# The first stage of a decoder block on one core: first weights laid over later buffers, two tiles mixed ahead of their neighbours' transposes, six normalisations on ScalarE, inverse deviations taken a step apart, output weights last

## The chip, the core and the metric

The kernel runs on one core of one Trainium2 chip. The metric is the device time in microseconds (us) of one execution, the median of several runs. The engines are TensorE (PE in the profile, PEld for its weight loads), VectorE (DVE), ScalarE (ACT), GpSimd (POOL) and SyncE (SP), which here issues all transfers. Each engine takes its own instructions strictly in the order in which they are written, and waits on semaphores.

## What is computed

A decoder block on 8 sequences of 128 tokens and width 512: a mixing layer, a cross attention with 32 query heads in 8 groups, and a gated feed-forward layer with tiled weights and low-rank additions, each on a layer-normalised input and added to the residual.

```
attn = einsum('ds,td->st', w1, w2) * sparse_mask
x = x + gelu(einsum('bds,st->bdt', layernorm(x), attn) + b2)
q = rope(layernorm(x) @ wq);  k = rope(ctx @ wk);  v = ctx @ wv
x = x + softmax(q k^T / sqrt(128) + mask) v @ wo
h = layernorm(x)
x = x + lin2(silu(lin1(h)) * lin3(h))     # lin: tiled weight + low-rank term
```

## The kernel before

A tile is one sequence b: 128 tokens on the partitions and 512 columns of `xres`. Every large product is formed of three matmuls on high and low parts of both operands (`three`, lines 258 to 260). So each operand is first copied by ScalarE to a rounded high part, and another engine subtracts that from the original for the low part: VectorE for the first weights (L946), the mixing matrix (L964) and the transposed tiles (L939), GpSimd for the streamed chunks (L1215).

Weights and context come as chunks of 128x512, 256 KB each, through a ring `stg` of four buffers. Chunks 0 to 7 are the first weights w1 and w2, 8 to 15 the transposed context, 16 to 20 wk and four wq of the first head group, 21 and 22 wv, 23 to 26 wo. SyncE loads a chunk when the chunk four before it has been subtracted.

The first stage, which is all that the change touches, goes like this. TensorE forms w1 times w2 in four steps k of 12 matmuls. VectorE multiplies it with the sparse mask (`atf`, L961), and both engines split it in four row blocks. Then there is a loop over steps b = 0 to 10 with LAG = 3. In step b TensorE transposes a normalised tile of the first norm, (1, b+2), and one of the second norm, (2, b-3), mixes tile b (12 matmuls and a bias product, L494), and from step 7 on makes the early projections 0 to 6 (`project`, `early_tiles`). ScalarE copies high parts, copies chunks and applies Gelu (L738). GpSimd adds the Gelu to the residual (L1242), raises the variance to -1/2 for the inverse deviation (`rstd`, L1223 in pairs for the first norm, L1246 for the second), subtracts chunks and adds the rotary halves (`add_rope`, L1229). VectorE takes statistics (L914 to L920), normalises into a two-tile buffer `xn` (L924), splits (L939) and multiplies projections by the rotary tables (`rope`, L985 to L988). Tiles of the second norm are statistics of x after the mixing.

The waits that matter: a transposition waits for `xn` and for the split (`tr_lo`) of the tile two transposes before. Projection t waits for its chunks (`chunk_lo`) and for the rotary step of tile t-2 (`rope_mul`). The projections on queries wait for the splits of four tiles. After the first stage come 64 attention slots, two of them written out and 48 in a hardware loop. Slot 0 begins with the first score product (L521), which needs five projected and rotated tiles. In slot 1 TensorE transposes the softmax tile of slot 0 (L532), which GpSimd has normalised (L1258) behind all its first-stage work.

The order on each engine is written by hand; the loops over b in the functions for each engine set it. In the text the inverse deviation of tile b for the second norm is called the inverse of tile b.

Of the kernel before, what the change touches and what calls it, by code (L numbers as in the profile page):

```python
# [21 lines left out]
P = 128  # L22
# [23 lines left out]
RING = 4  # L46
# [41 lines left out]
def decoder_block(nc, stream, x, mask, consts, spmask, b2, w1q, w3q, w2q, a_cols, bg_rows, bu_rows,  # L88
                  a2_cols, b2_rows, out):
    with ExitStack() as ctx:  # L90
# [15 lines left out]
        nmean = sb(ctx, "nmean", [P, B])  # L106
        shift = sb(ctx, "shift", [P, B])
# [23 lines left out]
        stg = sb(r2, "stg", [P, RING, 512])  # L131
        cT_h = sb(r2, "cT_h", [P, KC, TOK], F32R)
# [92 lines left out]
        in_stg = [sem(f"in_stg{r}") for r in range(RING)]  # L225
        chunk_hi, chunk_lo, wlo = sem("chunk_hi"), sem("chunk_lo"), sem("wlo")
        agg, vepd, powd, xnd = sem("agg"), sem("vepd"), sem("powd"), sem("xnd")
# [42 lines left out]
        def chunk_dst(c):  # L270

            if c < CH_A:
                hi, lo = (w2_h, w2_l) if c % 2 else (w1_h, w1_l)
                return hi[:, c // 2], lo[:, c // 2]
            if c < CH0:
# [11 lines left out]
        def chunk_src(c):  # L287

            src = stg[:, c % RING, :]
            if c >= CH0 and place_of(c)[1][0] == "v":  # L290
                return src.rearrange("p (k c) -> p k c", k=KC)
            return src
# [15 lines left out]
        turns_a = [(1, 0), (1, 1)]  # L308
        for b in range(B + LAG):
            turns_a += [(1, b + 2)] * (b + 2 < B) + [(2, b - LAG)] * (b >= LAG)  # L310
# [3 lines left out]
        early_tiles = {B - 1: [0], B: [1, 2], B + 1: [3, 4], B + 2: [5, 6]}  # L314
        PRE = 4

        def early_chunks(b):

            rest, steps = CH0 + CH_EVEN - CH_A - PRE, B + LAG - 1
            return range(CH_A + PRE + rest * min(b, steps) // steps,  # L320
                         CH_A + PRE + rest * min(b + 1, steps) // steps)
# [45 lines left out]
        def _(sp):  # L367
            def load_chunk(c, turn=None, src=None):
                if c >= RING:

                    if c - RING < CH_A:
                        sp.wait_ge(wlo, c - RING + 1)
                    else:
                        sp.wait_ge(chunk_lo, at(c - RING - CH_A + 1, RING, turn))
                sp.dma_start(stg[:, c % RING, :], stream[c] if src is None else src)\
                  .then_inc(in_stg[c % RING], 16)
# [3 lines left out]
            sp.dma_start(cst[:], consts).then_inc(in_cst, 16)  # L380
            for b in range(2):
                sp.dma_start(xres[:, b, :], x[b]).then_inc(in_x[b], 16)
            for c in range(RING, CH_A):
                load_chunk(c)
            sp.dma_start(b2_raw[:], b2).then_inc(in_b2, 16)
            for b in range(2, 4):
                sp.dma_start(xres[:, b, :], x[b]).then_inc(in_x[b], 16)
            sp.dma_start(spm[:], spmask.rearrange("(m p) t -> p m t", p=P)).then_inc(in_spm, 16)
            for b in range(4, B):
                sp.dma_start(xres[:, b, :], x[b]).then_inc(in_x[b], 16)  # L390
            sp.dma_start(maskq[:], mask.rearrange("b q k -> q b k")).then_inc(in_mask, 16)
            for c in range(CH_A, 4 * RING):
                load_chunk(c)
            with sp.Fori(0, (NCH - 4 * RING) // RING) as turn:
                for r in range(RING):
                    place = sp.snap(turn * RING + (4 * RING + r))
                    load_chunk(4 * RING + r, turn, stream[bass.ds(place, 1)].rearrange("a p n -> (a p) n"))
# [27 lines left out]
        def _(pe):  # L425
# [5 lines left out]
            for k in range(KC):  # L431
# [9 lines left out]
            def transpose_a(norm, b):  # L441
                i = place_a[norm, b]
                pe.wait_ge(xnd, i + 1)
# [7 lines left out]
            def project(t, turn):  # L451

                half, e = t // TE, t % TE
                g = half // 2

                pe.wait_ge(chunk_lo, at(first_chunk(g) + e - CH_A + 1, CPT, turn))
# [13 lines left out]

            pe.wait_ge(in_cst, 16)
            transpose_a(1, 0)
            transpose_a(1, 1)


            for b in range(B + LAG):
                if 0 < b and b + 2 < B:
                    transpose_a(1, b + 2)
                if b >= LAG:
                    transpose_a(2, b - LAG)  # L480
                if b < B:
                    pe.wait_ge(tr_lo, place_a[1, b] + 1)
                    if b >= 2:
                        pe.wait_ge(gel, b - 1)
                    cols = slice(b * S, (b + 1) * S)
                    for k in range(KC):
                        if b == 0:
                            pe.wait_ge(at_lod, k + 1)
                        three(pe, ps[:, 6 + b % 2, :], xT_h[:, k, cols], xT_l[:, k, cols],
                              at_h[:, k, :], at_l[:, k, :], k == 0, False)  # L490
                    if b == 0:
                        pe.wait_ge(b2_lo, 1)
                        pe.wait_ge(b2_rest, 1)
                    pe.matmul(ps[:, 6 + b % 2, :], ones[:], b2_s[:], start=False, stop=True)\  # L494
                      .then_inc(ymm, 1)
                if b == 0:
                    transpose_a(1, 2)
# [4 lines left out]
            def transpose_c(b):  # L502
                pe.wait_ge(xnd, len(turns_a) + b + 1)
# [916 lines left out]
```

## Time and profile before

| | |
|---|---|
| median of 3 runs | 723.83 us (723.80 to 723.88) |
| the profiled execution | 723.44 us, of which the span is 721.7 us |
| PE busy | 701.8 us, 97% |
| DVE, ACT, POOL busy | 491.2, 308.9, 353.5 us |
| granted TensorE clock | full in all slices of the span |

A row of the timeline gives the start, the duration, the engine, the line, the operation with output and input, and in brackets the idle time before it and what ended it. Matmuls overlap, so the distance of two starts is what they cost, not their duration. POOL's durations are rough, and there too the distance of starts is used.

### The profile page before, as it was taken

How to read it: one execution, taken by the hardware profiler on the slowest of the kernel's cores; microseconds unless marked ns; L12 is line 12 of the kernel's file. 1: busy time of each engine (PE TensorE's matmuls, PEld its weight loads, DVE VectorE, ACT ScalarE, POOL GpSimd, SP SyncE). 2: the span in 40 equal slices, each digit the busy share in tenths (PEclk: the TensorE clock that was granted, in tenths of full speed). 3: DMA queues.
4: the chain of work that ended last, by engine and by line, in shares of the span. 5: the costliest groups of instructions: out<-in, count | busy, mean ns of one | idle time of the engine just before them, and what ended most of it. 6: DMA issues, size and time to landing. Idle time of an engine off the chain costs nothing. (4 is left out here: it accounts for less than half of the span.)

```text
span 721.7 us, 11824 instructions
## 1 busy us (share of the span) xinstructions
PE 701.8 (97%) x3634; PEld 583.6 (81%) x3634; DVE 491.2 (68%) x1294; ACT 308.9 (43%) x917; POOL 353.5 (49%) x300
## 2 busy tenths in 40 slices
PE   8689999999999999999999999999999999999997
PEld 7577888888888888888888888888888887766675
DVE  6977766666666566667666666676666567679956
ACT  5642334343544342434343434343444335975431
POOL 1698534353546243536452425464434243577633
PEclk9999999999999999999999999999999999999999
DMA  8523111111111010101110111021101007000011
GB/s 302 177 87 89 45 31 30 31 44 30 45 45 44 30 29 30 44 29 44 44 53 21 29 30 44 29 52 47 48 16 30 1 1 199 1 1 1 0 59 58
DMA packets 19774, 35.50 MB, mean 49 GB/s; under 512 B 2651, under 2 KB 3931, under 8 KB 19731
## 3 DMA queue, kind: packets, MB, share of 16 engines
q1 hardware_dynamic: 19731, 35.01, 16.2%
q8 instruction: 17, 0.28, 0.2%
q14 instruction: 26, 0.21, 0.1%
HBM read 32.91 MB, written 2.10 MB: 49 GB/s over the span
## 5 line engine op out<-in xcount | busy, mean ns | idle before, releaser
L1258 POOL TENSOR_TENSOR pr<-pr,rc 128x512 f32<-128x512 f32 x64 | 66.6, 1041 | 293.9 <-DVE rc L1082 293.9
L764 ACT CAST pT_h<-ps 128x512 fp32r<-128x512 f32 x64 | 37.5, 585 | 240.9 <-PE ps L532 240.9
L1034 DVE TENSOR_TENSOR pT_l<-ps,pT_h 128x512 fp32r<-128x512 f32 x64 | 44.2, 691 | 104.7 <-ACT pT_h L764 104.6
L258 PE MATMUL ps<-wo_h,o_h 128*128 128x512 f32 x256 | 106.5, 416 | 1.2 <-DVE o_l L1046 1.0
L1229 POOL TENSOR_TENSOR qr<-qr,rot 128x512 f32<-128x512 f32 x80 | 102.6, 1290 | 9.9 <-DVE rot L988 9.9
L258 PE MATMUL ps<-xT_h,wq_h 128*128 128x512 f32 x256 | 104.1, 407 | 0.8 <-DVE rot L988 0.7
L804 ACT ACTIVATE pr<-pr,nmx 128x128 f32<-128x128 f32 x256 | 99.8, 393 | 11.8 <-DVE nmx L1063 11.8
L260 PE MATMUL ps<-xT_h,wq_l 128*128 128x512 f32 x256 | 100.4, 392 | 0.0
L260 PE MATMUL ps<-wo_h,o_l 128*128 128x512 f32 x256 | 100.2, 391 | 0.0
L259 PE MATMUL ps<-wo_l,o_h 128*128 128x512 f32 x256 | 100.2, 391 | 0.0
L259 PE MATMUL ps<-xT_l,wq_h 128*128 128x512 f32 x256 | 99.7, 389 | 0.0
L521 PEld LDWEIGHTS ps<-qr 128*128 128x128 f32 x512 | 66.9, 191 | 5.2
L521 PE MATMUL ps<-qr 128*128 128x128 f32 x512 | 67.4, 274 | 0.0
L985 DVE TENSOR_TENSOR qr<-ps,cst 128x512 f32<-128x512 f32 x80 | 55.3, 691 | 14.2 <-PE ps L260 13.1
L1063 DVE CUSTOM_DVE_ANT_0 pr<-ps,maskq 128x128 f32<-128x128 f32 x256 | 58.6, 285 | 2.9 <-issue 2.9
L258 PEld LDWEIGHTS ps<-wo_h,o_h 128*128 128x128 f32 x256 | 48.2, 188 | 11.3 <-DVE o_l L1046 2.6
L260 PEld LDWEIGHTS ps<-wo_h,o_l 128*128 128x128 f32 x256 | 48.0, 188 | 11.1
L260 PEld LDWEIGHTS ps<-xT_h,wq_l 128*128 128x128 f32 x256 | 48.0, 188 | 10.5
L258 PEld LDWEIGHTS ps<-xT_h,wq_h 128*128 128x128 f32 x256 | 48.2, 188 | 10.0 <-issue 1.8
L987 DVE TENSOR_TENSOR rot<-ps,cst 64x512 f32<-64x512 f32 x80 | 55.4, 693 | 1.1
L988 DVE TENSOR_TENSOR rot<-ps,cst 64x512 f32<-64x512 f32 x80 | 54.7, 684 | 1.1
L259 PEld LDWEIGHTS ps<-xT_l,wq_h 128*128 128x128 f32 x256 | 48.3, 189 | 8.5
(156 smaller groups left out, 1514.1 us busy)
## 6 DMA issues: line engine op xcount, KB each, us to landing
stg<-in_stream SPq DMA_DIRECT2D x96, 256.0 KB, 2.7
xres<-in_x SPq DMA_DIRECT2D x8, 256.0 KB, 7.2
out<-ost SPq DMA_DIRECT2D x7, 256.0 KB, 2.0
spm<-in_spmask SPq DMA_DIRECT2D x1, 1024.0 KB, 8.2
g_raw<-in_w1q SPq DMA_DIRECT2D x1, 688.0 KB, 4.6
g_raw<-in_w3q SPq DMA_DIRECT2D x1, 688.0 KB, 7.8
bg_raw<-in_bg_rows SPq DMA_DIRECT2D x1, 516.0 KB, 8.7
bu_raw<-in_bu_rows SPq DMA_DIRECT2D x1, 516.0 KB, 11.2
```

What stands on the lines that cost most here:

```text
L258: pe.matmul(dst, a_hi, b_hi, start=first, stop=False)
L259: pe.matmul(dst, a_hi, b_lo, start=False, stop=False)
L260: return pe.matmul(dst, a_lo, b_hi, start=False, stop=last)
L521: mm = pe.matmul(scores[:, n % 2, h, :], qr[:, n // 4 % 2, 1 + h, cols], qr[:, n // 4 % 2, 0, cols], start=True, stop=True)
L804: last = act.activation(pr[:, n % 2, h, :], pr[:, n % 2, h, :], ACT.Exp, bias=nmx[:, n % 2, h:h + 1], scale=-1.0, accum_out=rs[:, n % 2, h ...
L985: dve.tensor_tensor(qr[:, half % 2, e, :].rearrange("p (b s) -> p b s", b=4), src, table(0, DK, cosT), ALU.mult)
L987: dve.tensor_tensor(dst[0:h], src[h:DK], table(h, DK, sinT), ALU.mult)
L988: dve.tensor_tensor(dst[h:DK], src[0:h], table(0, h, sinT), ALU.mult).then_inc(rope_mul, 1)
L1034: dve.tensor_tensor(pT_l[:], ps[:, 4, :], f(pT_h[:]), ALU.subtract).then_inc(pT_lod, 1)
L1063: last = dve.tensor_tensor_reduce(pr[:, n % 2, h, :], scores[:, n % 2, h, :], maskq[:, b, :], -1.0, HIGHEST, ALU.add, ALU.min, nmx[:, n % ...
L1229: pool.tensor_tensor(qr[:, half % 2, e, :], qr[:, half % 2, e, :], rot[:, t % 2, :], ALU.add)\
L1258: pool.tensor_tensor(pr[:, n % 2], pr[:, n % 2], rc[:, n % 2, :].rearrange("p (h a) -> p h a", a=1) .to_broadcast([P, HG, P]), ALU.mult).t ...
```

## The change

In the order of the stage:

- Chunks 4 to 7 go to a buffer of their own, `first_w`, which lies where `cT_h` comes later. They are issued without a wait, the constants and two x tiles after chunk 5. The sparse mask is issued before x tile 3.
- The eight transposes of tiles 0 and 1 stand before the last step of the weight product. Tiles 0 and 1 are mixed together, row block by row block. Mixed tiles go to four banks of PSUM instead of two. In the steps from 3 on the mixing of tile b stands ahead of the two transposes of the step.
- Tiles 2 to 7 of the first norm are normalised by ScalarE, as scale times x plus a shift; VectorE keeps the first two and all of the second norm, and computes the negated mean for six tiles.
- GpSimd takes inverses one by one. That of tile b for the second norm stands in step b+3, the step of its normalisation and transposition, ahead of the residual; before, it stood in step b+1.
- Chunks are reordered: context of the first half, wk and wq, context of the second half, wv, wo. The four of wo come last in the stage. Projections 0 to 4 stand in steps 6, 7, 8, 9, 9 instead of 7, 8, 8, 9, 9; 5 and 6 stay in step 10.

The core of the diff, with lines that differ only in counting left out:

```diff
+        first_w = sb(r3, "first_w", [P, CH_A - RING, 512])
...
-        early_tiles = {B - 1: [0], B: [1, 2], B + 1: [3, 4], B + 2: [5, 6]}
+        early_tiles = {6: [0], 7: [1], 8: [2], 9: [3, 4], 10: [5, 6]}
+        chunks_by = {0: 0, 1: 1, 2: 2, 3: 3, 4: 4, 5: 6, 6: 9, 7: 11, 8: 13, 9: 15, 10: 15, 11: CH_CTX + CH_EVEN}
...
+            for k in range(KC - 1):
+                weight_product(k)
             pe.wait_ge(in_cst, 16)
             transpose_a(1, 0)
             transpose_a(1, 1)
+            weight_product(KC - 1)
+            for k in range(KC):
+                pe.wait_ge(at_lod, k + 1)
+                for b in range(2):
+                    if k == 0:
+                        pe.wait_ge(tr_lo, place_a[1, b] + 1)
+                    mix(b, k)
+                if k == 1:
+                    transpose_a(1, 2)
...
+            for b in range(3, B + LAG):
+                if b < B:
+                    mix_all(b)
+                if b + 2 < B:
                     transpose_a(1, b + 2)
+                transpose_a(2, b - LAG)
                 for t in early_tiles.get(b, []):
                     project(t, None)
...
+            def norm_a(b):
+                i = place_a[1, b]
+                act.wait_ge(powd, powers(0, b))
+                act.wait_ge(tr, i - 1)
+                apply_norm(xn[:, i % 2, :], 0, b).then_inc(xn_act, 1)
...
+            for b in range(2, B + LAG + 1):
+                if b + 3 < B:
+                    stats_x(b + 3)
+                if LAG <= b < B + LAG:
                     norm_a(2, b - LAG)
+                if b + 1 < B:
+                    split_a(1, b + 1)
+                if b - 1 >= LAG:
+                    split_a(2, b - 1 - LAG)
+                for t in early_tiles.get(b - 1, []):
+                    rope(t, None)
+                if b - 2 < B:
+                    dve.wait_ge(x1d, b - 1)
+                    norm_stats(1, b - 2)
...
+            for b in range(2, B + LAG + 1):
+                if LAG <= b < B + LAG:
+                    inverse(1, b - LAG)
+                if b - 1 < B:
+                    residual(b - 1)
+                if b + 3 < B:
+                    inverse(0, b + 3)
+                for t in early_tiles.get(b - 1, []):
+                    add_rope(t, None)
                 for c in early_chunks(b):
                     chunk(c)
```

GpSimd near the end of the stage, before: `rstd` is an inverse, `xres` a residual, `qr` a rotary addition, the others subtractions of chunks.

```order
L1246 TENSOR_TENSOR rstd<-vep,cst 128x1
L1215 TENSOR_TENSOR wv_l<-stg,wv_h 128x4x128
L1242 TENSOR_TENSOR xres<-xres,yb 128x512
L1246 TENSOR_TENSOR rstd<-vep,cst 128x1
L1215 TENSOR_TENSOR wv_l<-stg,wv_h 128x4x128
L1215 TENSOR_TENSOR wo_l<-stg,wo_h 128x512
L1229 TENSOR_TENSOR qr<-qr,rot 128x512
L1246 TENSOR_TENSOR rstd<-vep,cst 128x1
L1215 TENSOR_TENSOR wo_l<-stg,wo_h 128x512
L1229 TENSOR_TENSOR qr<-qr,rot 128x512 x2
```

Now, from the inverse of tile 5 to the first softmax normalisation (`pr`):

```order
L1334 TENSOR_TENSOR rstd<-vep,cst 128x1
L1340 TENSOR_TENSOR xres<-xres,yb 128x512
L1345 TENSOR_TENSOR qr<-qr,rot 128x512
L1326 TENSOR_TENSOR cT_l<-stg,cT_h 128x512 x2
L1334 TENSOR_TENSOR rstd<-vep,cst 128x1
L1345 TENSOR_TENSOR qr<-qr,rot 128x512
L1326 TENSOR_TENSOR wv_l<-stg,wv_h 128x4x128 x2
L1334 TENSOR_TENSOR rstd<-vep,cst 128x1
L1345 TENSOR_TENSOR qr<-qr,rot 128x512 x4
L1326 TENSOR_TENSOR wo_l<-stg,wo_h 128x512 x4
L1373 TENSOR_TENSOR pr<-pr,rc 128x512
```

The inverses of the last tiles stand between rotary additions and subtractions now, where one rotary addition stood before the last inverse; and the four of `wo_l` stand together behind the last rotary addition of the stage.

VectorE at the same place, before: `xn` is a normalisation, `xT_l` a split, the pair `qr` and `rot` a rotary step, `stats` to `vep` statistics.

```order
L985 TENSOR_TENSOR qr<-ps,cst 128x512
L987 TENSOR_TENSOR rot<-ps,cst 64x512
L988 TENSOR_TENSOR rot<-ps,cst 64x512
L939 TENSOR_TENSOR xT_l<-ps,xT_h 128x4x128
L914 BN_STATS stats<-xres 128x6
L916 BN_AGGR mv<-stats 128x2
L920 TENSOR_SCALAR vep<-mv 128x1
L924 TENSOR_SCALAR xn<-xres,mv,rstd 128x512
L985 TENSOR_TENSOR qr<-ps,cst 128x512
```

And now, steps 9 and the beginning of 10:

```order
L1037 TENSOR_SCALAR xn<-xres,mv,rstd 128x512
L1044 TENSOR_TENSOR xT_l<-ps,xT_h 128x4x128
L1106 TENSOR_TENSOR qr<-ps,cst 128x512
L1108 TENSOR_TENSOR rot<-ps,cst 64x512
L1109 TENSOR_TENSOR rot<-ps,cst 64x512
L1022 BN_STATS stats<-xres 128x6
L1024 BN_AGGR mv<-stats 128x2
L1028 TENSOR_SCALAR vep<-mv 128x1
L1037 TENSOR_SCALAR xn<-xres,mv,rstd 128x512
L1044 TENSOR_TENSOR xT_l<-ps,xT_h 128x4x128
```

In both the rotary step follows a normalisation. Before, its inverse had been taken two steps earlier; now it is the one at the head of the same step on GpSimd.

## Rows read from the trace of the kernel before

**Rows 1.** Busy time by stretch: PE, PEld, DVE, ACT, POOL, clock, DMA, GB/s
```profile
10.00:20.00 10.00, 8.61 (x41) 6.67 (x39) 9.12 (x20) 6.22 (x12) 2.21 (x2) 1.00 1.00 322
...
30.00:40.00 10.00, 7.65 (x40) 6.25 (x41) 8.66 (x18) 5.37 (x10) 10.00 (x10) 1.00 0.36 112
...
120.00:700.00 580.00, 575.12 (x3016) 481.79 (x3015) 388.01 (x1074) 250.19 (x784) 275.64 (x229) 1.00 0.13 36
```

**Rows 2.** Waits of PE up to 110 us: total us, times, longest
```profile
PE ps L447 <- DVE xn L924: 4.8, 5, 1.9
PE ps L258 <- DVE xT_l L939: 3.0, 1, 3.0
...
PE ps L258 <- ACT w_h L695: 0.6, 1, 0.6
```

**Rows 3.** Timeline of PE: start, duration, instruction
```profile
36.83 0.48 PE L258 MATMUL ps<-at_h,xT_h 128*128 128x512 f32 x1
...
49.26 0.66 PE L447 MATMUL ps<-cst,xn 128*128 128x128 f32 x4
49.67 0.48 PE L258 MATMUL ps<-at_h,xT_h 128*128 128x512 f32 x1
...
52.49 0.39 PE L494 MATMUL ps<-b_s,ones 128*128 128x512 f32 x1
...
59.70 0.60 PE L447 MATMUL ps<-cst,xn 128*128 128x128 f32 x4
...
76.67 0.47 PE L258 MATMUL ps<-xT_h,wq_h 128*128 128x512 f32 x1 [0.28 <-DVE rot L988]
...
79.51 1.05 PE L521 MATMUL ps<-qr 128*128 128x128 f32 x8
...
88.23 0.60 PE L532 MATMUL ps<-cst,pr 128*128 128x128 f32 x4
```

**Rows 4.** Timeline of ACT: a Gelu, and a normalisation of the last stage
```profile
49.41 0.60 ACT L738 ACTIVATE yb<-ps 128x512 f32<-128x512 f32 x1 [1.38 <-PE ps L494]
...
620.39 0.29 ACT L749 ACTIVATE shift<-nmean,rstd 128x1 f32<-128x1 f32 x1 [0.58 <-POOL rstd L1274]
620.72 0.82 ACT L756 ACTIVATE xn<-xres,shift,rstd 128x512 f32<-128x512 f32 x1
```

**Rows 5.** Timeline of POOL
```profile
50.09 1.30 POOL L1242 TENSOR_TENSOR xres<-xres,yb 128x512 f32<-128x512 f32 x1 [1.51 <-ACT yb L738]
51.34 0.55 POOL L1246 TENSOR_TENSOR rstd<-vep,cst 128x1 f32<-128x1 f32 x1
...
69.66 1.29 POOL L1229 TENSOR_TENSOR qr<-qr,rot 128x512 f32<-128x512 f32 x1 [2.09 <-DVE rot L988]
...
81.88 1.28 POOL L1229 TENSOR_TENSOR qr<-qr,rot 128x512 f32<-128x512 f32 x1 [1.87 <-DVE rot L988]
84.75 1.04 POOL L1258 TENSOR_TENSOR pr<-pr,rc 128x512 f32<-128x512 f32 x1 [1.58 <-DVE rc L1082]
```

**Rows 6.** Timeline of DVE
```profile
17.81 2.48 DVE L961 TENSOR_TENSOR atf<-ps,spm 128x512 f32<-128x512 f32 x4 [0.54 <-DMA spm<-in_spmask]
...
62.63 0.68 DVE L914 BATCH_NORM_STATS2 stats<-xres 128x6 f32<-128x512 f32 x1
...
63.65 0.55 DVE L924 TENSOR_SCALAR xn<-xres,mv,rstd 128x512 f32<-128x512 f32 x1
64.11 0.69 DVE L985 TENSOR_TENSOR qr<-ps,cst 128x512 f32<-128x512 f32 x1
...
65.52 0.68 DVE L988 TENSOR_TENSOR rot<-ps,cst 64x512 f32<-64x512 f32 x1
...
69.61 1.62 DVE L924 TENSOR_SCALAR xn<-xres,mv,rstd 128x512 f32<-128x512 f32 x1
```

**Rows 7.** Groups of POOL instructions up to 80 us: busy us, mean ns
```profile
L1215 POOL TENSOR_TENSOR cT_l<-stg,cT_h 128x512 fp32r<-128x512 f32 x8 | 10.6, 1350 | 5.9 <-ACT cT_h L695 5.9
...
L1246 POOL TENSOR_TENSOR rstd<-vep,cst 128x1 f32<-128x1 f32 x8 | 5.0, 626 | 0.4 <-DVE vep L920 0.4
```

More of the change, by code:

```diff
@@ L385, in _ @@
[L385 to L390, printed above, removed]
+                sp.dma_start(chunk_src(c), stream[c]).then_inc(in_w[c - RING], 16)
+                if c == RING + 1:
+                    sp.dma_start(cst[:], consts).then_inc(in_cst, 16)
+                    load_x(0)
+                    load_x(1)
@@ L391, in _ @@
+            sp.dma_start(b2_raw[:], b2).then_inc(in_b2, 16)
+            load_x(2)
+            sp.dma_start(spm[:], spmask.rearrange("(m p) t -> p m t", p=P)).then_inc(in_spm, 16)
+            for b in range(3, 6):
+                load_x(b)
+            for c in range(CH_A, CH_A + RING):
+                load_chunk(c)
+                if c < CH_A + 2:
+                    load_x(c - CH_A + 6)
             sp.dma_start(maskq[:], mask.rearrange("b q k -> q b k")).then_inc(in_mask, 16)
-            for c in range(CH_A, 4 * RING):
+            for c in range(CH_A + RING, 6 * RING):
@@ L393, in _ @@
                 load_chunk(c)
-            with sp.Fori(0, (NCH - 4 * RING) // RING) as turn:
+            with sp.Fori(0, (NCH - 6 * RING) // RING) as turn:
                 for r in range(RING):
-                    place = sp.snap(turn * RING + (4 * RING + r))
-                    load_chunk(4 * RING + r, turn, stream[bass.ds(place, 1)].rearrange("a p n -> (a p) n"))
+                    place = sp.snap(turn * RING + (6 * RING + r))
+                    load_chunk(6 * RING + r, turn, stream[bass.ds(place, 1)].rearrange("a p n -> (a p) n"))
@@ L429, in _, with weight_product @@
                 pe.matmul(ps[:, 7, 0:P], idle[:], idle[:], start=True, stop=True)
-            for k in range(KC):
+            def weight_product(k):
                 pe.wait_ge(chunk_hi, 2 * k + 2)
@@ L469, in project, with mix, mix_bias, mix_all @@
                 mm.then_inc(tile_mm, 1)
+            def mix(b, k):
+                cols = slice(b * S, (b + 1) * S)
+                three(pe, ps[:, y_bank[b % 4], :], xT_h[:, k, cols], xT_l[:, k, cols],
+                      at_h[:, k, :], at_l[:, k, :], k == 0, False)
+            def mix_bias(b):
+                pe.matmul(ps[:, y_bank[b % 4], :], ones[:], b2_s[:], start=False, stop=True).then_inc(ymm, 1)
+            def mix_all(b):
+                pe.wait_ge(tr_lo, place_a[1, b] + 1)
+                if b >= 4:
+                    pe.wait_ge(gel, b - 3)
+                for k in range(KC):
+                    mix(b, k)
+                mix_bias(b)
+            for k in range(KC - 1):
+                weight_product(k)
             pe.wait_ge(in_cst, 16)
@@ L473, in _ @@
             transpose_a(1, 1)
-            for b in range(B + LAG):
-                if 0 < b and b + 2 < B:
-                    transpose_a(1, b + 2)
[L479 to L497, printed above, removed]
+            weight_product(KC - 1)
+            for k in range(KC):
+                pe.wait_ge(at_lod, k + 1)
+                for b in range(2):
+                    if k == 0:
+                        pe.wait_ge(tr_lo, place_a[1, b] + 1)
+                    mix(b, k)
+                if k == 1:
+                    transpose_a(1, 2)
+            transpose_a(1, 3)
+            pe.wait_ge(b2_lo, 1)
+            pe.wait_ge(b2_rest, 1)
+            mix_bias(0)
+            mix_bias(1)
+            mix_all(2)
+            transpose_a(1, 4)
+            for b in range(3, B + LAG):
+                if b < B:
+                    mix_all(b)
+                if b + 2 < B:
+                    transpose_a(1, b + 2)
+                transpose_a(2, b - LAG)
                 for t in early_tiles.get(b, []):
@@ L712, in _, with split_at @@
                .then_inc(b2_rest, 1)
-            for m in range(KC):
+            def split_at(m):
                 act.wait_ge(attd, m + 1)
@@ L755, in norm_c @@
                     act.wait_ge(tile_mm, TE * 2 * KV)
[L756 to L757 removed]
+                apply_norm(xn3[:, b % 2, :], 2, b).then_inc(xn_act, 1)
             def split_p(m, turn):
@@ L909, in norm_stats @@
             def norm_stats(norm, b):
-                i = norm * B + b
+                i = place_s[norm, b]
                 if i >= 2:
```

258 lines of the change are left out of this document (142 added, 116 removed).

## The prediction

> **What bounds the kernel now.** I read first the busy time by stretch [rows 1]. From 120 to 700 us TensorE is busy 575.12 of 580 us, and the change touches nothing there, so whatever happens before the first scores moves the end by the same amount. The part in question ends when TensorE starts the first score product, at 79.51 us [rows 3]. Inside it there is slack, but not on every engine: from 30 to 40 us GpSimd is busy all 10.00 us and VectorE 8.66, TensorE 7.65 [rows 1]. The waits of TensorE up to 110 us come next [rows 2]: 4.8 us in five waits for a normalised tile of VectorE, 3.0 us for the first low part xT_l, 0.6 us for a first weight. Last I read the order within a step on GpSimd and VectorE, with the rows for what each operation takes.
>
> Units, all start to start. Twelve matmuls of 512 columns take 2.82 us (49.67 to 52.49 [rows 3]), so 0.23 each; one tile's mixing is 13 of them, 2.95; one projection 12, 2.73; one group of four transposes 0.41 (49.26 to 49.67 [rows 3]). On GpSimd a residual addition is 1.25 (50.09 to 51.34), and I take the same for a subtraction and a rotary addition (1.28 to 1.30 us long); an inverse deviation is 0.55 long and I take 0.52 between starts [rows 5]. On VectorE a statistics chain is 1.02 (62.63 to 63.65 [rows 6]) with 1.17 to GpSimd's inverse, 1.1 with the added negation, a split 0.61 (four operations like it take 2.48 at 17.81 [rows 6]), a rotary step 2.1 (64.11 to the end of its third part at 66.20 [rows 6]), and with the handover to GpSimd 2.18.
>
> **One price needs care: VectorE's normalisation.** Alone it takes 0.55 us (at 63.65 [rows 6]). The one at 69.61 took 1.62 and ended at 71.23, 0.28 after the end (70.95) of the GpSimd addition that had started at 69.66 [rows 5, 6]. So a normalisation that meets a 128x512 GpSimd operation waits until it has finished. In the changed order GpSimd goes from the inverse straight into a residual addition, 0.52 after the inverse starts, and VectorE can start only about 0.60 after; so it ends at 0.52+1.29+0.28 = 2.09, and VectorE goes on at 2.02, instead of 1.10 when GpSimd is idle. The Trainium skill, SBUF — State Buffer, section "Who interferes with whom", says that the one of the two that issues first keeps the shared ports for its whole instruction. By it the remaining normalisations hang on a race of 0.08 us, and with VectorE the winner the time is rival B's, 726.9; the trace follows the rule only loosely, since at 69.61 the recorded start was the earlier one and it still waited.
>
> **Part by part, up to the mixing.**
> - First weights overlaid: chunks 4 and 5 no longer wait for a ring slot. The 0.6 us wait and what follows it go. Eight transposes (0.8) are put before the last weight product, where they stood behind it. So the product ends about when it did, near 18, with the transposes done and its first block ready near 16.4, before the mask is.
> - The sparse mask is issued ahead of one x tile of 256 KB, 0.8 us at the 322 GB/s of this stretch [rows 1]. Before, VectorE used it at 17.81 as it landed [rows 6]; now I expect 17.0. From there VectorE runs, 0.6 each: products 0 and 1, 0.2 of waiting, low part 0, split of tile 1, product 2, low part 1, product 3, low part 2, statistics of tile 3 (1.1), low part 3, started at 23.1. TensorE mixes tiles 0 and 1 row by row behind it and ends both at 26.4; tile 2 follows at 26.45, tile 3 at 29.85. This is the gain, about 7 us of lead at tile 3.
> - Six normalisations on ScalarE: 0.29 for the shift and 0.82 for the tile, 1.15 from first start to end [rows 4]. ScalarE has room; they leave VectorE. Their price on the path is nothing while each is asked for a step ahead, which it is.
> - The inverse deviations: before, the inverse of tile t for the second norm stands a step after its mixing, two steps ahead of use. Now it stands at the head of the step in which VectorE normalises and TensorE transposes, and the first norm's inverses come singly from tile 2 on, where they came in pairs.
>
> **GpSimd's queue sets the pace.** Its run starts with the residual of tile 0 at 27.3 (bias product done 26.4, Gelu at 26.7, the addition 50.09-49.41 = 0.68 after [rows 4, 5]). Two residuals, an inverse and a subtraction bring it to the first inverse of the second norm at 31.6. In steps 3 to 5 two rows compete. GpSimd's is 3.54, 3.54 and 4.27 long (inverse, residual, inverse, subtraction; in step 5 inverse, residual, two subtractions). VectorE's, from one inverse to the next statistics, is 2.02+0.61+1.17 = 3.80 in step 3 and, with a second split, 4.41 in steps 4 and 5. So the inverses follow at 35.4, 39.8 and 44.2, and after an inverse, a residual and three subtractions, 5.52, the one for tile 4 starts at **49.7**. TensorE, with 47.25 reached if it never waited (from 29.85: four mixings, seven transposes, one projection) and 2.9 us of waits for splits that stand behind blocked normalisations, ends the first projection at 50.1; before, with one more mixing and transpose, it was there at 59.70 [rows 3], so the lead is 59.70-50.1-3.4 = 6.2 us.
>
> **Then a closed loop begins, which is the step that decides.** In steps 7 to 10 each engine's row is: GpSimd inverse, (residual), rotary addition, two subtractions; VectorE normalise, split, rotary, statistics. The rotary stands behind the normalisation on VectorE, the next inverse behind the rotary addition and the subtractions on GpSimd. One turn costs 2.02+0.61+2.18+3x1.25 = 8.56 with a residual in it (steps 7, 8), and 0.60+0.50+0.61+2.18+3.75 = 7.64 without (step 9). TensorE has 6.1, 3.1 and 5.9 us of work in these steps. Nothing of the sort exists before, where the inverses stand early. Inverses start at 49.7, 58.3, 66.9, 74.5. TensorE waits some 4.2, 4.5, 1.8 and 2.3 us, the last for the rotary of tile 3: projection 5 at 74.5+0.60+0.50+0.61+2.17 = 78.4, projection 6 (behind rotary 4, 2.1, and the split of tile 7, 0.65) at 81.15, where it was 76.67; the first scores 2.84 later at 84.0 against 79.51 [rows 3]. **Loss 4.5.**
>
> **Output weights last.** Four subtractions now stand between the last early rotary addition and the first softmax normalisation. The addition starts 81.88-76.67 = 5.21 after projection 6 [rows 3, 5]; plus 1.25, four subtractions 5.0, the normalisation 1.04 [rows 5] and a handover gives 12.55. TensorE wants that tile 88.23-76.67 = 11.56 after projection 6 [rows 3]. Before, GpSimd did it at 84.75 with over 2 us to spare. **Loss 1.0 to 1.4, taken 1.2.** ScalarE's casts for it are cheap there, and the slot after finds GpSimd caught up.
>
> **Sum.** 4.5+1.2 = 5.7. Against the profiled execution's 723.44 that is 729.1; the median of the runs is 723.83, 0.4 above it: **729.5**.
>
> **Bounds.** Low: mask at 16.4 (-0.6), all normalisations win their race (-2.6, rival B), output weights 0.9 instead of 1.2: 723.83+2.2 = 726.0. High: mask as late as before (+0.8); subtractions at their mean of 1.35 and inverses at 0.63, as the groups have them [rows 7], which are 0.05 to 0.1 more between starts over 23 and 10 operations: +2; 0.3 more on the output weights; handovers 0.5: 733.1. I take 725.5 to 733.5.
>
> **Rivals.**
> - A, the forecast, 728 to 731.5. Chance 0.52.
> - B, the loop, but VectorE's normalisations win their races: each turn of steps 7 and 8 is 0.94 shorter and the earlier steps give 0.7 of waiting back: 5.7-2.6 = 3.1, 726.9. For it: 0.08 us is little, and the records place starts no better; against: the normalisation at 69.61 [rows 6]. Chance 0.20.
> - C, late mask and slow GpSimd operations, 731.5 to 733.5. Chance 0.15.
> - D, the other side: the lead is kept. This holds if the GpSimd work of steps 7 to 10 hides behind TensorE, from a turn below 5.9 us. Then from tile 7's mixing at 50.1 TensorE has 2.95+4x0.41+6x2.73 = 21.0 of work, scores at 71.1: 8.4 gained, 1.2 lost to the output weights: 716.6. A milder form removes only the 4.8 us of waits for VectorE's tile [rows 2]: 719.0. For it: TensorE's largest waits are exactly these. Against: a turn has three 128x512 GpSimd operations and 2.8 of VectorE in series, which is in the code and in the rows. Chance 0.08. The Trainium skill, Perfetto Trace Analysis, section "Optimizing Scalar/DVE Operations", says that offloading from a saturated VectorE to ScalarE can help; it would make the milder form, and here the row that speaks against it is that GpSimd, not VectorE, is full at 30 to 40 us.
> - E, the two cancel within 1.4 us, which needs the inverse for tile 4 by 45.5: chance 0.05.
>
> A measurement tells 0.2% (1.4 us) from no change. Faster: D, 0.08. Same: E, 0.05. Slower: A, B, C, 0.87. The range holds A, B and C, 0.87.
>
> **What the profile after would show.** Tile 3's mixing near 29.9 (before 36.83 [rows 3]) and tile 7's near 50; GpSimd without gaps from 27 to 50; inverses of the second norm 7.5 to 8.6 apart at the end, with GpSimd idle between each and the rotary addition; TensorE waiting over 10 us for VectorE in the last three transposes and projection 5; first scores near 84; a wait of about 1.2 for pr. Wrong would be: scores before 79.5, or the last inverses less than 6.5 us apart.

## The result, and the profile after

The changed kernel takes **731.85 us** (median of 4 runs, 730.24 to 732.71) against 723.82 of the kernel before beside it: ratio 1.011, 95% interval 1.0097 to 1.0123. It is slower by 8 us. The profiled execution took 730.24 us, with a span of 728.5 against 721.7, so it explains 6.8 us. It was the quickest of the four.

TensorE's waits up to 115 us, in us in total, number, longest, as in [rows 2]:

```profile
PE ps L500 <- DVE xn L1037: 7.4, 4, 3.9
PE ps L263 <- DVE rot L1109: 2.0, 1, 2.0
PE ps L500 <- DVE xT_l L1044: 1.6, 4, 1.0
...
PE ps L605 <- POOL pr L1373: 0.8, 1, 0.8
```

The lines have moved: transposes are L500, the three products L263 to L265, VectorE's normalisation L1037. The 3.0 us wait for the first low part has gone; a wait of 1.1 us for the first block of the mixing matrix stands there. The wait for a normalised tile has grown from 4.8 to 7.4 us, 7.1 of it in three waits at the end of the stage. The wait for a rotary step is 2.0 us at one place, where it was 0.9 in three. The four short waits of the transposes for a split and the wait for pr are new.

TensorE's timeline: mixing of tile 3, second-norm transposes of tiles 5, 6 and 7, projections 5 and 6, first scores, first softmax tile, as in [rows 3]:

```profile
30.04 0.48 PE L263 MATMUL ps<-at_h,xT_h 128*128 128x512 f32 x1
...
60.73 1.12 PE L500 MATMUL ps<-cst,xn 128*128 128x128 f32 x4 [3.92 <-DVE xn L1037]
...
68.23 0.66 PE L500 MATMUL ps<-cst,xn 128*128 128x128 f32 x4 [1.76 <-DVE xn L1037]
...
75.79 0.66 PE L500 MATMUL ps<-cst,xn 128*128 128x128 f32 x4 [1.43 <-DVE xn L1037]
...
78.48 0.47 PE L263 MATMUL ps<-cT_h,wk_h 128*128 128x512 f32 x1 [2.04 <-DVE rot L1109]
...
82.90 0.39 PE L263 MATMUL ps<-xT_h,wq_h 128*128 128x512 f32 x1
...
85.67 1.05 PE L594 MATMUL ps<-qr 128*128 128x128 f32 x8
...
95.37 0.66 PE L605 MATMUL ps<-cst,pr 128*128 128x128 f32 x4 [0.82 <-POOL pr L1373]
```

Tile 3 is mixed 6.8 us earlier than before (30.04 against 36.83). The first scores come 6.16 us later (85.67 against 79.51). So 13 us are lost in between. With 0.82 for the softmax tile that is 6.98, within 0.2 of the span.

GpSimd's timeline, as in [rows 5], from the inverse of tile 4:

```profile
50.14 0.55 POOL L1334 TENSOR_TENSOR rstd<-vep,cst 128x1 f32<-128x1 f32 x1
50.65 1.29 POOL L1340 TENSOR_TENSOR xres<-xres,yb 128x512 f32<-128x512 f32 x1
54.90 1.30 POOL L1345 TENSOR_TENSOR qr<-qr,rot 128x512 f32<-128x512 f32 x1 [2.96 <-DVE rot L1109]
56.16 2.49 POOL L1326 TENSOR_TENSOR cT_l<-stg,cT_h 128x512 fp32r<-128x512 f32 x2
58.62 0.54 POOL L1334 TENSOR_TENSOR rstd<-vep,cst 128x1 f32<-128x1 f32 x1
...
67.04 0.55 POOL L1334 TENSOR_TENSOR rstd<-vep,cst 128x1 f32<-128x1 f32 x1
...
74.60 0.55 POOL L1334 TENSOR_TENSOR rstd<-vep,cst 128x1 f32<-128x1 f32 x1
```

This is the closed loop: inverses 8.48, 8.42 and 7.56 us apart. GpSimd is idle for some 3 us ahead of each rotary addition, waiting for VectorE, and VectorE is idle for 3.2 us ahead of the normalisations at 59.20 and 67.63, waiting for GpSimd's inverse.

VectorE's timeline: normalisations with a GpSimd residual at work (the first two), and without (the last):

```profile
50.72 1.50 DVE L1037 TENSOR_SCALAR xn<-xres,mv,rstd 128x512 f32<-128x512 f32 x1 [1.97 <-POOL rstd L1334]
...
59.20 1.48 DVE L1037 TENSOR_SCALAR xn<-xres,mv,rstd 128x512 f32<-128x512 f32 x1 [3.24 <-POOL rstd L1334]
...
67.63 0.55 DVE L1037 TENSOR_SCALAR xn<-xres,mv,rstd 128x512 f32<-128x512 f32 x1 [3.22 <-POOL rstd L1334]
```

The first ends at 52.22, 0.28 after the end (51.94) of the residual that started at 50.65.

One thing stands in the windows of 2 us that no row of before prepared for. Columns as in [rows 1], the granted clock third from the end:

```profile
60.00:62.00 2.00, 1.27 (x5) 1.25 (x6) 1.99 (x4) 0.12 (x1) 0.39 (x1) 0.50 0.34 131
62.00:64.00 2.00, 2.00 (x6) 1.54 (x5) 1.96 (x3) 1.50 (x3) 0.65 (x1) 0.50 0.00 0
...
72.00:74.00 2.00, 2.00 (x11) 1.62 (x9) 0.00 (x0) 0.00 (x0) 2.00 (x3) 1.00 0.00 0
...
80.00:82.00 2.00, 2.00 (x6) 1.63 (x5) 1.15 (x2) 0.64 (x2) 1.28 (x1) 0.50 0.00 0
```

After the wait of 3.92 us, and again after 1.43 and 2.04, TensorE ran at the lower of its two levels, 1.2 GHz instead of 2.4: 6 matmuls in 2 us instead of 11. Projection 5 took 82.90-78.48 = 4.42 us instead of the 2.73 of the prediction's units.

### The profile page after: what moved, and what is told of

It is laid out like the page before. It is cut to its first block and busy times, and to the rows that moved or that the text cites. A ratio compares the mean times of both kernels' runs of the same rounds, so it can differ in the third digit from the quotient of the medians.

```text
span 728.5 us, 11810 instructions
## 1 busy us (share of the span) xinstructions
PE 704.6 (97%) x3634; PEld 585.3 (80%) x3634; DVE 489.2 (67%) x1294; ACT 314.6 (43%) x929; POOL 352.6 (48%) x303
## 5 line engine op out<-in xcount | busy, mean ns | idle before, releaser
L1145 DVE TENSOR_TENSOR pT_l<-ps,pT_h 128x512 fp32r<-128x512 f32 x64 | 44.2, 691 | 104.2 <-ACT pT_h L872 104.1
L263 PE MATMUL ps<-wo_h,o_h 128*128 128x512 f32 x256 | 106.6, 416 | 1.2 <-DVE o_l L1157 1.0
L263 PE MATMUL ps<-xT_h,wq_h 128*128 128x512 f32 x256 | 104.9, 410 | 0.0
L265 PE MATMUL ps<-xT_h,wq_l 128*128 128x512 f32 x256 | 100.9, 394 | 0.0
L265 PE MATMUL ps<-wo_h,o_l 128*128 128x512 f32 x256 | 100.5, 392 | 0.0
L265 PEld LDWEIGHTS ps<-wo_h,o_l 128*128 128x128 f32 x256 | 48.0, 188 | 11.2
L265 PEld LDWEIGHTS ps<-xT_h,wq_l 128*128 128x128 f32 x256 | 48.5, 189 | 10.6
L263 PEld LDWEIGHTS ps<-wo_h,o_h 128*128 128x128 f32 x256 | 48.1, 188 | 10.9 <-DVE o_l L1157 2.6
L263 PEld LDWEIGHTS ps<-xT_h,wq_h 128*128 128x128 f32 x256 | 49.0, 191 | 8.5
```

Source lines behind the costliest of these rows:

```text
L263: pe.matmul(dst, a_hi, b_hi, start=first, stop=False)
L265: return pe.matmul(dst, a_lo, b_hi, start=False, stop=last)
L1145: dve.tensor_tensor(pT_l[:], ps[:, 4, :], f(pT_h[:]), ALU.subtract).then_inc(pT_lod, 1)
```

## Experiments

Each run is a kernel of its own; ratios are against the kernel before, timed on the same chip. Unless said otherwise the edit is made to the changed kernel. The theories are the prediction's closed loop and its four subtractions ahead of pr, and the clock, which the profile after brought up. One thing moves by itself between the profiled executions: ScalarE casts the last but one first weight when its transfer has landed, at 11.50 in the changed kernel and between 10.58 and 11.98 in the runs below, and the stage behind it shifts roughly along. Shifts of the first scores by less than 1 us are read with that in mind.

**1. The inverse a step earlier.** In GpSimd's function, with the list of turns to match:

```diff
-                if LAG <= b < B + LAG:
-                    inverse(1, b - LAG)
                 if b - 1 < B:
                     residual(b - 1)
                 if b + 3 < B:
                     inverse(0, b + 3)
                 for t in early_tiles.get(b - 1, []):
                     add_rope(t, None)
+                if b - 2 < B:
+                    inverse(1, b - 2)
                 for c in early_chunks(b):
                     chunk(c)
```

> Only GpSimd's order is changed: the inverse deviation of tile b for the second norm stands behind the rotary addition of step b+2 and ahead of its subtractions, no longer at the head of step b+3. Theory 1, the closed loop: the turns of steps 7 to 9 fall from 8.5, 8.4 and 7.6 us to about 6, the rotary step of tile 0 no longer waits, projection 5 starts near 70 instead of 78.5 and the first scores come near 75 instead of 85.7; the time falls by about 10 us, to 721 to 723, below the kernel before. Theory 2, the loss is VectorE blocked by GpSimd's long operations: the normalisations still meet one, so at most 1 to 2 us are gained, 730. Theory 3, GpSimd has simply too much work before the first scores: its amount is unchanged, so the time stays near 731.

Measured: **721.64 us**, ratio 0.9964 (0.9953 to 0.9975), 10.2 us below the changed kernel and 2 below the one before. GpSimd's timeline:

```profile
54.31 0.56 POOL L1334 TENSOR_TENSOR rstd<-vep,cst 128x1 f32<-128x1 f32 x1
...
60.31 0.55 POOL L1334 TENSOR_TENSOR rstd<-vep,cst 128x1 f32<-128x1 f32 x1
...
66.28 0.56 POOL L1334 TENSOR_TENSOR rstd<-vep,cst 128x1 f32<-128x1 f32 x1
```

These are the inverses of tiles 5 to 7, behind rotary additions. The turn is 6.0 us instead of 8.4, projection 5 starts at 71.12 instead of 78.48, 7.4 us earlier, and the first scores come at 76.77, 8.9 us earlier. The other 1.5 us is the clock, as projections 5 and 6 run at full pace here. The clock fell in this run too, to 0.50 from 64 to 66 us behind a wait of 2.58 us, but there projection 5 had to wait for its rotary step afterwards all the same. The place of one short instruction in each turn cost 9 us in the profile and 10 in the medians: more than the whole loss, so the other parts together gain.

**2. Output weights a step earlier.**

```diff
-        chunks_by = {..., 9: 15, 10: 15, 11: CH_CTX + CH_EVEN}
+        chunks_by = {..., 9: 15, 10: CH_CTX + CH_EVEN, 11: CH_CTX + CH_EVEN}
```

> Only the four chunks of output weights move on ScalarE and GpSimd, from step 11 to the end of step 10, ahead of the last two rotary additions. If they cost what was said, TensorE's wait for the first softmax tile (0.8 us in the profile after, 1.0 with the restart) goes and the time falls by 1.0 us, with the first scores where they are. Rival: the wait is hidden by something else next to it, and the time stays.

Measured: 729.61 us, ratio 1.0081 (1.0064 to 1.0097). The wait for pr is gone: the transposes start at 94.04, 8.72 after the scores at 85.32. The profiled span falls by 1.3 us: 0.8 is the wait and 0.35 the first scores, which come earlier with the first weight, cast at 11.10. The medians differ by 2.2, but the two kernels were timed beside different runs, and their intervals touch at 1.0097. The size of this term stays between 0.8 and 2.

**3. TensorE kept busy while it waits.** Products of a tile of zeros into an idle bank:

```diff
+                for i in range({8: 19, 9: 8, 10: 6}.get(b, 0)):
+                    pe.matmul(ps[:, 6, 0:P], idle[:], idle[:], start=True, stop=True)
                 transpose_a(2, b - LAG)
+                for i in range({10: 9}.get(b, 0)):
+                    pe.matmul(ps[:, 6, 0:P], idle[:], idle[:], start=True, stop=True)
```

> TensorE's long waits in steps 8 to 10 are filled with products of a zero tile into a free bank: 19 before the transposes of tile 5, 8 before those of tile 6, 6 before those of tile 7, 9 before projection 5, some 0.2 us each, shorter in sum than each wait. In the profile after the granted clock fell to half in 58 to 66 us and again in 79.5 to 82.7 us, and projection 5 took 4.4 us instead of 2.7. Theory 1, the clock follows the waits: it stays full, projection 5 takes 2.7, first scores near 84.0, 1.7 us gained in the profile, and the runs lie closer together than the 2.5 us they did, near 729.5. Theory 2, the clock fell for another reason: nothing changes.

Measured: 729.45 us, ratio 1.008 (1.0063 to 1.0097). The windows of 2 us:

```profile
60.00:62.00 2.00, 2.00 (x14) 1.75 (x13) 1.97 (x4) 1.27 (x3) 0.00 (x0) 1.00 0.01 3
...
70.00:72.00 2.00, 2.00 (x6) 1.52 (x5) 1.05 (x4) 0.00 (x0) 1.90 (x2) 0.53 0.03 8
...
80.00:82.00 2.00, 2.00 (x10) 1.68 (x9) 0.64 (x2) 1.19 (x2) 1.06 (x1) 1.00 0.00 0
```

The last nine products and the start of projection 5:

```profile
76.82 2.17 PE L574 MATMUL ps<-idle 128*128 128x128 f32 x18
78.75 0.48 PE L263 MATMUL ps<-cT_h,wk_h 128*128 128x512 f32 x1
```

Where the waits were filled, the clock stayed full, and projection 5 took 2.82 us (78.75 to 81.57) instead of 4.42. Ahead of tile 6's transposes (67.48) the eight products left 2.27 us of the wait open, and behind it alone the clock fell. So here the fall follows the waits, and it had cost 1.6 us on projection 5.

The first scores came at 84.29, near the 84.0 of the sum without a clock term, but that is in part luck. The whole stage ran 0.8 us earlier here (the inverse of tile 4 at 49.36 instead of 50.14, the first weight cast at 10.80). Against that, the nine products outlasted the wait: the rotary step that projection 5 needs ended at 77.55, and it started 1.0 us later than it could. Nor do the runs lie closer together, as theory 1 expected: they span 2.1 us (728.77 to 730.88), against 2.5.

**4. Both edits, 1 and 2.**

> Both: the inverses early as in the first kernel and the output weights in step 10 as in the second. If they are separate, 1 us less than the first kernel, 720 to 722, which is 2 to 4 us below the kernel before; if GpSimd's amount of work is what counts next, the same as the first.

Measured: 721.63 us, ratio 0.9967 (0.9956 to 0.9978), the same as run 1. The wait for pr is gone, but the first scores come at 78.31 instead of 76.77. TensorE's timeline shows why, transposes of tile 6, those of tile 7, projection 5:

```profile
62.49 0.66 PE L500 MATMUL ps<-cst,xn 128*128 128x128 f32 x4 [2.56 <-DVE xn L1037]
...
68.50 0.66 PE L500 MATMUL ps<-cst,xn 128*128 128x128 f32 x4
71.19 0.55 PE L263 MATMUL ps<-cT_h,wk_h 128*128 128x512 f32 x1 [2.03 <-DVE rot L1109]
```

The start of projection 5 is the same (71.12 in run 1), but it takes 4.4 us here, at half clock (0.50 from 72 to 74 us): the gain was given back. Up to tile 6's transposes the two runs are alike, with waits of 2.58 and 2.56 us ahead of them. In run 1 the clock fell behind that wait, here it did not (1.00 from 62 to 68 us); it fell behind the next wait instead, 2.03 us, where the work was on the path.

**5. Both edits, with filling**: 5, 11 and 9 products ahead of the transposes of tiles 5 and 6 and of projection 5.

> The run with both edits (inverse a step earlier, output weights a step earlier), plus products of a tile of zeros that fill TensorE's waits: 5 ahead of the transposes of tile 5, 11 ahead of tile 6, 9 ahead of projection 5. Theory 1 (the gain of the earlier output weights was given back because TensorE's clock fell after the waits of 2.6 and 2.0 us): full clock from 50 to 80 us, first scores near 76.8 instead of 78.31, 1.5 us faster than that run, 720.1 in the median. Theory 2 (the fill costs the queue what it takes, or the clock falls anyway): first scores at 78.3 or later, 721.6 or more.

Measured: **723.29 us**, ratio 0.9993 (0.9984 to 1.0002). The stage did what theory 1 says: full clock everywhere, first scores at 76.60, of which 0.6 us is an earlier start of the stage (projection 5 at 70.62). But from there to the end it took 644.4 us, where run 4 took 641.6. In the attention slots TensorE stood idle for nothing that the trace shows:

```profile
231.68 1.15 PE L598 MATMUL ps<-qr 128*128 128x128 f32 x8 [0.72 <-issue]
...
375.81 1.15 PE L598 MATMUL ps<-qr 128*128 128x128 f32 x8 [0.99 <-issue]
...
380.01 0.63 PE L609 MATMUL ps<-cst,pr 128*128 128x128 f32 x4 [0.30 <-issue]
```

These 2.0 us are most of the 2.8. Run 9 looks into them.

**6. Statistics ahead of the rotary step.** Run 4, and on both engines of the loop:

```diff
+                if b - 2 < B:
+                    dve.wait_ge(x1d, b - 1)
+                    norm_stats(1, b - 2)
                 for t in early_tiles.get(b - 1, []):
                     rope(t, None)
-                if b - 2 < B:
-                    dve.wait_ge(x1d, b - 1)
-                    norm_stats(1, b - 2)
...
+                if b - 2 < B:
+                    inverse(1, b - 2)
                 for t in early_tiles.get(b - 1, []):
                     add_rope(t, None)
-                if b - 2 < B:
-                    inverse(1, b - 2)
```

> Again both edits, and in each step VectorE takes the statistics of the mixed tile ahead of the rotary step, and GpSimd its inverse ahead of the rotary addition. Theory 1 (a turn is long because statistics, inverse, rotary step and addition stand in one chain over two engines): the chain is cut, each engine's own row remains, GpSimd 5.5 us and VectorE 5.3; inverses of the second norm near 53.2, 58.9 and 63.1 instead of 54.4, 60.4 and 66.4, first scores near 73.5 instead of 78.3, and 716 to 718 in the median, depending on how long the clock stays down after a wait of some 2.7 us ahead of tile 6. Theory 2 (what remains is GpSimd's amount of work, not the chain): the inverses stay 6.0 us apart, scores at 77 or later, 721 to 722.

Measured: **719.69 us**, ratio 0.9941 (0.9927 to 0.9955). The inverses come at 53.34, 59.02 and 63.43, as expected: 5.7 and 4.4 apart, so the chain is cut. The first scores came at 76.64, not 73.5. Projection 5 started at 69.12, 0.15 after the rotary step that it waits for. Between it and projection 6 TensorE shows a new wait.

```profile
73.79 0.47 PE L263 MATMUL ps<-xT_h,wq_h 128*128 128x512 f32 x1 [1.67 <-POOL wo_l L1326]
```

The wait is put down to the subtraction of an output weight, which this projection doesn't need. What it also needs is the split of tile 7, and ScalarE's timeline has its first half late:

```profile
70.35 0.62 ACT L773 CAST wo_h<-stg 128x512 fp32r<-128x512 f32 x1 [3.45 <-DMA stg<-in_stream]
71.86 0.62 ACT L773 CAST wo_h<-stg 128x512 fp32r<-128x512 f32 x1 [0.89 <-DMA stg<-in_stream]
72.39 0.58 ACT L799 CAST xT_h<-ps 128x512 fp32r<-128x512 f32 x1
```

**7. The mask behind x tile 3**, as before, in the changed kernel.

> The changed kernel, with the sparse mask (1 MB) issued behind x tile 3 (256 KB), as it was before, instead of ahead of it. Theory 1 (the mask is what the mask product waits for when it comes later, and all of the stage hangs on it): the mask product starts near 17.9 instead of 17.20, GpSimd's first residual near 28.3 instead of 27.62, first scores near 86.3, 0.7 us slower than the changed kernel, 732.5. Theory 2 (the mask lands early enough either way): 17.20 as before, within 0.3 us of the changed kernel.

Measured: 730.38 us, ratio 1.0094 (1.0079 to 1.011). Theory 1 falls. VectorE's mask product started at 16.37, not later, right behind the split of tile 0 in its queue:

```profile
16.37 1.28 DVE L1052 TENSOR_TENSOR atf<-ps,spm 128x512 f32<-128x512 f32 x2
```

That the whole stage runs 0.8 us earlier here need be no effect of the edit: ScalarE's cast of the last but one first weight came at 10.63 instead of 11.50, when its transfer landed, and its queue goes on from there without a gap of note to the high part of tile 0. In run 3, with the mask where the changed kernel has it, that cast came at 10.80 and the mask product at 16.44.

**8. Two of four output weights earlier.** Run 6 with

```diff
-        chunks_by = {..., 9: 15, 10: CH_CTX + CH_EVEN, 11: CH_CTX + CH_EVEN}
+        chunks_by = {..., 9: 15, 10: 17, 11: CH_CTX + CH_EVEN}
```

> The run with the statistics ahead of the rotary step, but only two of the four chunks of output weights a step earlier instead of all four. There projection 6 started at 73.79, 1.67 us late: the high part of tile 7, which its low part needs, stood in ScalarE's queue behind the casts of the last two of these chunks, which waited for their transfers (3.45 us of idle ahead of the cast at 70.35). Theory 1 (that queue is the cause): the high part of tile 7 near 69.8 instead of 72.39, projection 6 near 72.0, first scores near 74.8 instead of 76.64, no wait for pr, 717.9 in the median. Theory 2 (projection 6 waits for the subtraction of a chunk, as the row of waits names it): no change, 719.7, or a new wait for pr of up to 0.8 us.

Measured: **718.33 us**, ratio 0.9919 (0.9905 to 0.9932), the best of all: 13.5 us below the changed kernel, 5.6 below the one before. ScalarE's timeline:

```profile
66.59 0.62 ACT L773 CAST wo_h<-stg 128x512 fp32r<-128x512 f32 x1 [0.84 <-DMA stg<-in_stream]
68.64 0.59 ACT L799 CAST xT_h<-ps 128x512 fp32r<-128x512 f32 x1 [1.43 <-PE ps L500]
70.64 0.62 ACT L773 CAST wo_h<-stg 128x512 fp32r<-128x512 f32 x1 [1.41 <-DMA stg<-in_stream]
```

The high part is made at 68.64, as soon as TensorE has transposed. Projection 6 starts at 72.22 without a wait, the first scores come at 75.07 and pr is there in time (83.79). So a cast waiting for its transfer was the cause in run 6, not the named subtraction. The clock is not what differs: in run 6 it was 0.50 from 62 to 64 us and here 1.00, but projection 5 waits for its rotary step in both and starts no earlier here (69.42 against 69.12).

**9. Run 5, padded:** 17 products of 8 columns behind the last weight product, so that 42 are added in all, as in run 3.

> The run with both edits and 25 filling products, plus 17 products of 8 columns right behind the last weight product, where TensorE waits for the first low part anyway, so that 42 products are added in all, as in the first run with filling. In the run with 25 the first scores came at 76.60, as expected, but in the attention slots TensorE stood idle three times, 0.72, 0.99 and 0.30 us, for nothing that the trace shows, which no other run has. Theory 1 (the idle times hang on where the attention loop lies in TensorE's instruction stream, not on the work): none of them with 42 added, first scores within 0.3 of 76.6, 720.9 in the median. Theory 2 (they come from the filling itself or from the earlier start): the same idle times again, 723.3.

Measured: 724.52 us, ratio 1.0007 (0.9994 to 1.0021). None of the idle times of run 5 is there, and from the first scores (80.82) to the end it takes 641.6 us again. So they do not come from the filling itself. They may hang on how many instructions stand ahead of the loop, since runs with 0 and 42 added lack them and the one with 25 has them. But the stage also came 4.2 us later here, so that is not isolated, and how it would work is open. The time, expected at 720.9, was missed for another reason, in TensorE's timeline:

```profile
18.14 3.85 PE L549 MATMUL ps<-idle 128*128 128x8 f32 x34
21.85 0.59 PE L263 MATMUL ps<-at_h,xT_h 128*128 128x512 f32 x1
```

And the window behind them:

```profile
22.00:24.00 2.00, 2.00 (x6) 1.50 (x7) 1.90 (x6) 0.00 (x0) 0.92 (x1) 0.52 0.45 117
```

I had taken products of 8 columns for nearly free. They took 3.85 us, 0.11 from one record to the next, as those of 128 columns do in run 3, and right behind them the granted clock was 0.52 (22 to 24 us), though TensorE had not waited ahead of them. The first mixing moved by 3.2 us (21.85 against 18.61 in run 5) and the first scores by 4.2.

**10. Transposes ahead of the mixing again** in the changed kernel, from step 3 on.

```diff
-                if b < B:
-                    mix_all(b)
                 if b + 2 < B:
                     transpose_a(1, b + 2)
                 transpose_a(2, b - LAG)
+                if b < B:
+                    mix_all(b)
```

> The changed kernel with one of its parts undone: in the steps from 3 on the two transposes stand ahead of the mixing again, everything else as changed. Theory 1 (the mixing is what feeds GpSimd's residuals, and behind a transposition it waits for a normalisation that is blocked for 1.5 us): tile 3 is mixed from near 35.3 instead of 30.04, its residual comes near 39.5 instead of 36.2, and each later step of 3 to 6 loses up to 1 us; the inverse of tile 4 comes near 53 instead of 50.14, first scores near 88.7 instead of 85.67, 3 us slower than the changed kernel, near 734.5. Theory 2 (the residual has a step of slack, since the inverse at the head of the next step is that of an older tile): the inverse of tile 4 within 0.7 us of 50.14, and no change in time.

Measured: **739.81 us**, ratio 1.0223 (1.0196 to 1.025), 8 us slower than the changed kernel. The direction is theory 1's, the size is not. TensorE's timeline has the reason, the ends of the mixings of tiles 3, 4 and 5 and the transposes between them:

```profile
39.31 0.40 PE L531 MATMUL ps<-b_s,ones 128*128 128x512 f32 x1
42.40 1.09 PE L500 MATMUL ps<-cst,xn 128*128 128x128 f32 x8 [2.69 <-ACT xn L814]
...
46.08 0.39 PE L531 MATMUL ps<-b_s,ones 128*128 128x512 f32 x1
49.16 1.09 PE L500 MATMUL ps<-cst,xn 128*128 128x128 f32 x8 [2.69 <-ACT xn L814]
...
52.84 0.39 PE L531 MATMUL ps<-b_s,ones 128*128 128x512 f32 x1
```

And the largest of TensorE's waits, as in [rows 2]:

```profile
PE ps L500 <- ACT xn L814: 7.1, 3, 2.7
```

A turn is 6.76 us. ScalarE has the Gelu of the mixed tile ahead of its normalisation, and the transposes of the next step wait for that normalisation: mixing, Gelu, normalisation, transposes, mixing, in one circle. With the mixing first the steps of tiles 4 to 6 are 4.4 us long. So with this order on ScalarE a normalisation there is free only while the mixing stands ahead of the transposes.

## Why the prediction was right, point by point

The forecast was case A, 729.5 us, and the time is 731.85, inside the range. The sign and the main mechanism held; one term was missing. By its number alone the median lies just above case A's 731.5, in the band of case C. But C's causes did not come: the mask product started at 17.20, near the 17.0 of the forecast, and GpSimd's inverses came within 0.5 us of the forecast. The profiled execution took 730.24 us against a forecast of 729.1 for it: 1.7 more for the clock, 0.4 less for the output weights, and 0.2 less in the rest.

- **The mixing starts early** (tile 3 at 29.85, tile 7 at 50.1): measured 30.04 and 50.52. Right. But the reason given for 17.0, the landing of the mask, was wrong: run 7 moved the mask with no loss. The product waited for VectorE's queue, and that for ScalarE's, which rides on the last first weights.
- **ScalarE's normalisations cost nothing on the path**: true in this order, and only in it, which the prediction did not see: the mixing ahead of the transposes is what makes it true (run 10). The Trainium skill, Perfetto Trace Analysis, section "Optimizing Scalar/DVE Operations", says that offloading from a saturated VectorE may make sense. The trace of the changed kernel agrees, as TensorE never waits for these normalisations; in run 10 it doesn't bear that out, as they are TensorE's largest wait there, 7.1 us.
- **GpSimd's queue sets the pace to the inverse of tile 4** (35.4, 39.8, 44.2, 49.7): measured 35.64, 40.00, 44.44, 50.14. Right.
- **The closed loop** (8.56, 8.56, 7.64): measured 8.48, 8.42, 7.56. Projection 5 at 78.4: measured 78.48. Right, and run 1 shows that the place of the inverse is the cause.
- **Blocked normalisations**: all those that met a residual ended 0.28 to 0.30 after it; rival B, 726.9, falls. The residual's record starts first there (50.65 against 50.72). By the rule of the Trainium skill, SBUF — State Buffer, section "Who interferes with whom", that the first to issue keeps the ports, VectorE should lose, and the trace agrees there. Recorded starts this close don't decide it: at 69.61 in the kernel before, and at 64.75 in run 6 (a rotary addition at 64.79), the normalisation's record is the earlier one, and it still took 1.62 and 1.63 us.
- **Projection 5 to projection 6 in 2.75 us** (78.4 to 81.15) is the step that failed. It took 4.42, at half clock. The sum had no term for the clock, although it forecast waits of 4.5 us; the one long wait of before, 3.0 us [rows 2], was followed by full clock, and I took that for the rule. **1.7 us** in the profiled execution. The other three runs are up to 2.5 us longer than it, which the forecast's 0.4 between profiled execution and median did not cover. What makes that difference is open: two of them have the same mean clock as the profiled one, 0.993, and filling the waits did not bring the runs closer together (run 3). The clock also explains most of why the wait ahead of tile 6 was 1.76 instead of 4.5: projection 2 filled it, at half speed. At full clock, in run 3, 4.2 us lie between that projection and the transposes. So TensorE's four last waits add up to 9.2 us, where the forecast had over 10.
- **Output weights last, 1.2**: measured 0.82 in the profile, and its removal gave between 0.8 and 2.
- **Rival D** (716.6 or 719.0, the lead is kept) was refuted for this kernel, but it names what the stage could give. Run 8 gets to 718.33 once the turn is below TensorE's own work.

In sum: 4.5 for the loop and the lead together, 1.7 for the clock and 0.8 for the output weights make 7.0 of the 6.8 profiled.

## What to carry to other kernels

Where two engines work for each other, write down one turn as a circle: each wait, its releaser, and what stands ahead of that in its queue. The place of one 0.5 us instruction in each turn was worth 9 to 10 us, more than the 6.8 us of lead that the rest of the change had won by tile 3. Price a wait of TensorE with a second end, at which the work behind it runs at half clock, if that work is on the path: it cost 1.6 us on projection 5, and nothing in run 1, where the slowed projections had a wait behind them. And when a row names a releaser that the waiting instruction doesn't need, look for the other semaphore it waits on.

## What the runs showed of the hardware that was not expected

- TensorE's granted clock went from 1.00 to 0.50 (2.4 to 1.2 GHz) behind waits of 3.92 and 2.04 us, and stayed low for 3 to 5 us of busy work. Products of zeros in the wait kept it at 1.00. Not every wait does it. Two pairs of runs are nearly alike up to the wait and differ behind it: 2.58 us in run 1 with a fall and 2.56 in run 4 without; 2.26 us in run 6 with a fall and 2.26 in run 8 without. In the kernel before the clock was 1.00 behind a wait of 3.05 us that ended at 22.21. What tells them apart is open. The windows of run 6, run 8 and the kernel before:

```profile
62.00:64.00 2.00, 2.00 (x6) 1.52 (x5) 1.92 (x5) 0.49 (x1) 1.97 (x3) 0.50 0.29 93
...
62.00:64.00 2.00, 2.00 (x10) 1.63 (x10) 1.92 (x5) 0.59 (x1) 2.00 (x3) 1.00 0.27 51
...
22.00:24.00 2.00, 1.79 (x8) 1.50 (x9) 2.00 (x5) 0.98 (x2) 0.30 (x1) 1.00 0.62 227
```

- It also fell to 0.52 behind 3.85 us of products of 8 columns, with no wait ahead of them. These cost as much each as products of 128 columns: 0.11 us from one record to the next.
- With 25 products more ahead of the attention loop there were idle times of 0.72, 0.99 and 0.30 us inside it, with no releaser in the trace; with 42 more there were none. Only these counts were tried.
- A cast in ScalarE's queue that waits 3.45 us for its transfer holds up the copies behind it. What looks like a weight's order in memory is also an order in that queue.
